# Expert blocks: 16 of 512 routed rows and 3 of 256 in place of 19 of 512

## The diff under test

The list now has two parts: 16 blocks of 512 rows and 3 of 256. Rows of an expert are counted in units of 256; pairs of units go to the large blocks first, odd units fill the rest of the 16, and the remainder goes to the 3 small ones. All loops of the experts stage take their sizes from `ROWS` and `SUBS`. Constants of the list are made early. The number of pieces (19 x 12) and of weight transfers stays.

```diff
-ROUTED_TILES = (2 * T + EXPERTS * 511) // 512
+FULL, SINGLE = 16, 3
+ROUTED_TILES = FULL + SINGLE
+UNIT = 256
+UNITS = T // UNIT
...
+                    step(dve.tensor_reduce(total, over[:], AX_X, ALU.add))
+                    step(dve.tensor_reduce(pairs, over[:].rearrange("p e (k two) -> p e k two", two=2)[:, :, :, 1], AX_X, ALU.add))
+                    sums_before(up_pairs, pairs)
+                    step(dve.tensor_scalar(up_pairs, up_pairs, float(FULL), None, ALU.min))
+                    step(dve.scalar_tensor_tensor(out=odd, in0=pairs, scalar=-2.0, in1=total, op0=ALU.mult, op1=ALU.add))
+                    sums_before(up_odd, odd)
...
+                    dve.tensor_copy(tile_b[:], blk[:, 0]).then_inc(listed, 1)
...
-    TB = 512
+    TILES = ROUTED_TILES
+    TB = 2 * UNIT
     TT = TB // P
-    TILES = ROUTED_TILES
+    ROWS = [TB] * FULL + [UNIT] * SINGLE
+    SUBS = [n // P for n in ROWS]
+    BEFORE = [sum(SUBS[:i]) for i in range(TILES + 1)]
...
-                    for t in range(TT):
+                    for t in range(SUBS[i]):
                         pool.indirect_dma_start(out, bass.IndirectOffsetOnAxis(ap=ids[:, i % 2, t:t + 1], axis=0),
...
-                            mm = pe.matmul(pu[:, j % RING, :], wr[:, a, j % WRING, c, :], xb[:, i % 2, b, c, :],
+                            mm = pe.matmul(pu[:, j % RING, 0:ROWS[i]], wr[:, a, j % WRING, c, :], xb[:, i % 2, b, c, 0:ROWS[i]],
...
-                    for t in range(TT):
+                    for t in range(SUBS[i]):
                         if q == 0 and i >= 1:
-                            pe.wait_ge(summed, TT * (i - 1) + t + 1)
+                            pe.wait_ge(summed, BEFORE[i - 1] + t + 1)
...
-                        dve.tensor_copy(hr[:, HI, j % RING], hs[:, j % RING]).then_inc(h_hi, 1)
+                        n = ROWS[i]
+                        dve.tensor_copy(hr[:, HI, j % RING, 0:n], hs[:, j % RING, 0:n]).then_inc(h_hi, 1)
                         dve.wait_ge(h_hi, j + 1)
-                        dve.tensor_tensor(hr[:, LO, j % RING], hs[:, j % RING], hr[:, HI, j % RING].bitcast(F32),
+                        dve.tensor_tensor(hr[:, LO, j % RING, 0:n], hs[:, j % RING, 0:n], hr[:, HI, j % RING, 0:n].bitcast(F32),
                                           ALU.subtract).then_inc(h_lo, 1)
```

More of the change, by code:

```diff
@@ L1009, in window @@
         count = s.sb("count", [P, 32])
+        under = s.sb("under", [P, EXPERTS + 1, EXPERTS])
+        step_i = s.sb("step_i", [P, TILES])
+        spare = s.sb("spare", [P, TILES])
+        e_unit = s.sb("e_unit", [P, EXPERTS])
         counts = s.sb("counts", [P, EXPERTS])
[L1011 to L1014, removed]
+        steps = s.sb("steps", [P, UNITS])
+        over = s.sb("over", [P, EXPERTS, UNITS])
+        units = s.sb("units", [P, 4, EXPERTS])
+        summed_to = s.sb("summed_to", [P, EXPERTS + 1, EXPERTS])
+        upto = s.sb("upto", [P, 4, EXPERTS + 1])
+        key = s.sb("key", [P, 2, EXPERTS])
         ge = s.sb("ge", [P, TILES, EXPERTS + 1])
-        blk = s.sb("blk", [P, 3, TILES])
+        pair = s.sb("pair", [P, TILES, EXPERTS])
+        blk = s.sb("blk", [P, 2, TILES])
         m0 = s.ps("m0", [P, 512])
@@ L1045, in window @@
         xg_out = [s.sem(f"xg_out{i}") for i in range(RS)]
+        const_step = s.sem("const_step")
         counted, listed = s.sem("counted"), s.sem("listed")
@@ L1171, in _ @@
                 pool.memset(ms[:, 0, :], 0.0)
-                pool.memset(te[:, 0:1], 0.0)
-                pool.memset(ge[:, :, EXPERTS:EXPERTS + 1].rearrange("p i e -> p (i e)"), 0.0)
                 pool.memset(row[:, :, TOKEN:XW], 0.0)
@@ L1532, in place, with list_constants, step_c @@
                     dve.wait_ge(placed, k + 1)
-                def list_tiles():
-                    step(dve.tensor_copy(count[:], count_i[:]))
-                    step(dve.tensor_scalar(steps[:], count[:, 0:8], 512.0, None, ALU.mult))
+                def list_constants():
+                    made_of = [0]
+                    def step_c(ins):
+                        ins.then_inc(const_step, 1)
+                        made_of[0] += 1
+                        dve.wait_ge(const_step, made_of[0])
+                    step_c(dve.tensor_copy(count[:], count_i[:]))
+                    step_c(dve.tensor_scalar(steps[:], count[:, 0:UNITS], float(UNIT), None, ALU.mult))
+                    step_c(dve.tensor_scalar(e_unit[:], count[:, 0:EXPERTS], float(UNITS), None, ALU.mult))
+                    step_c(dve.tensor_tensor(under[:], count[:, 0:EXPERTS + 1].rearrange("p (e o) -> p e o", o=1).broadcast_to(
+                        [P, EXPERTS + 1, EXPERTS]), count[:, 0:EXPERTS].rearrange("p (o j) -> p o j", o=1).broadcast_to(
+                        [P, EXPERTS + 1, EXPERTS]), ALU.is_gt))
+                    step_c(dve.tensor_scalar(step_i[:, 0:FULL], count[:, 0:FULL], 2.0, None, ALU.mult))
+                    step_c(dve.tensor_copy(step_i[:, FULL:TILES], count[:, 0:SINGLE]))
+                    step_c(dve.tensor_scalar(spare[:], step_i[:], -1.0, float(EXPERTS * UNITS), ALU.mult, ALU.add))
@@ new lines, in list_tiles, with sums_before @@
+                def list_tiles():
+                    def sums_before(to, v):
+                        step(dve.tensor_tensor(summed_to[:], under[:], v.rearrange("p (o j) -> p o j", o=1).broadcast_to(
+                            [P, EXPERTS + 1, EXPERTS]), ALU.mult))
+                        step(dve.tensor_reduce(to, summed_to[:], AX_X, ALU.add))
+                    total, pairs, odd, fulls = (units[:, k] for k in range(4))
+                    up_pairs, up_odd, up_full, up_single = (upto[:, k] for k in range(4))
@@ L1537, in list_tiles @@
                     dve.wait_ge(counted, 1)
                     step(dve.tensor_copy(counts[:], m0[:, 0:EXPERTS]))
-                    step(dve.tensor_tensor(over[:], counts[:].rearrange("p (e o) -> p e o", o=1).broadcast_to([P, EXPERTS, 8]),
-                                           steps[:].rearrange("p (o k) -> p o k", o=1).broadcast_to([P, EXPERTS, 8]),
+                    step(dve.tensor_tensor(over[:], counts[:].rearrange("p (e o) -> p e o", o=1).broadcast_to([P, EXPERTS, UNITS]),
+                                           steps[:].rearrange("p (o k) -> p o k", o=1).broadcast_to([P, EXPERTS, UNITS]),
@@ L1541, in list_tiles @@
                                            ALU.is_gt))
[L1542 to L1555, removed]
@@ L1556, in list_tiles @@
-                    step(dve.tensor_reduce(blk[:, 1, :], own[:], AX_X, ALU.add))
-                    step(dve.tensor_tensor(blk[:, 1, :], count[:, 0:TILES], blk[:, 1, :], ALU.subtract))
-                    step(dve.scalar_tensor_tensor(out=blk[:, 0, :], in0=blk[:, 0, :], scalar=8.0, in1=blk[:, 1, :],
-                                                  op0=ALU.mult, op1=ALU.add))
-                    step(dve.tensor_scalar(blk[:, 1, :], count[:, 0:TILES], cx[:, EXPERTS:EXPERTS + 1], None, ALU.is_ge))
@@ new lines, in list_tiles @@
+                    step(dve.tensor_reduce(pairs, over[:].rearrange("p e (k two) -> p e k two", two=2)[:, :, :, 1], AX_X, ALU.add))
[3 more added lines that the diff above has]
+                    sums_before(up_odd, odd)
+                    step(dve.tensor_scalar(up_odd, up_odd, up_pairs[:, EXPERTS:EXPERTS + 1], None, ALU.add))
@@ new lines, in list_tiles @@
+                    step(dve.tensor_scalar(up_odd, up_odd, float(FULL), None, ALU.min))
+                    step(dve.tensor_scalar(up_odd, up_odd, up_pairs[:, EXPERTS:EXPERTS + 1], None, ALU.subtract))
+                    step(dve.tensor_tensor(up_full, up_pairs, up_odd, ALU.add))
+                    step(dve.tensor_tensor(fulls, up_full[:, 1:EXPERTS + 1], up_full[:, 0:EXPERTS], ALU.subtract))
+                    step(dve.scalar_tensor_tensor(out=odd, in0=fulls, scalar=-2.0, in1=total, op0=ALU.mult, op1=ALU.add))
@@ new lines, in list_tiles @@
+                    step(dve.tensor_scalar(odd, odd, 0.0, None, ALU.max))
+                    sums_before(up_single, odd)
+                    for up_to, a, n in ((up_full, 0, FULL), (up_single, FULL, SINGLE)):
+                        step(dve.tensor_tensor(ge[:, a:a + n], count[:, 0:n].rearrange("p (i o) -> p i o", o=1).broadcast_to(
+                            [P, n, EXPERTS + 1]), up_to.rearrange("p (o e) -> p o e", o=1).broadcast_to([P, n, EXPERTS + 1]), ALU.is_ge))
+                    step(dve.tensor_tensor(own[:], ge[:, :, 0:EXPERTS], ge[:, :, 1:EXPERTS + 1], ALU.subtract))
@@ new lines, in list_tiles @@
+                    step(dve.tensor_tensor(pair[:], own[:], count[:, 0:EXPERTS].rearrange("p (o e) -> p o e", o=1).broadcast_to(
+                        [P, TILES, EXPERTS]), ALU.mult))
+                    step(dve.tensor_reduce(blk[:, 0], pair[:], AX_X, ALU.add))
+                    step(dve.tensor_copy(tile_e[:], blk[:, 0]))
```

(58 more changed lines are left out.)

## What the kernel has to compute

```python
scores = einsum('bsd,de->bse', x, gate_w) + gate_b      # 4 x 1024 tokens, d = 384, 4 experts
probs = softmax(scores)
topk_vals, topk_idx = top_k(probs, 2)
mask = sum(one_hot(topk_idx, 4), axis=-2)
masked = probs * mask
masked = masked / (sum(masked, -1) + 1e-09)
h = gelu(einsum('bsd,edh->ebsh', x, w1) + b1)           # hidden size 1536
y = einsum('ebsh,ehd->ebsd', h, w2) + b2
out = einsum('bse,ebsd->bsd', masked, y)
```

## Baseline

| What | Value |
|---|---|
| Time, median of 3 (lowest to highest) | 3639.67 us (3636.85 to 3639.68) |
| The profiled execution, its span | 3640.13 us, 3638.4 us |
| Granted TensorE clock, share of full | 0.956 over the span; 1.00 in 2624 to 3572 us |
| TensorE busy in 2624 to 3572 us | 936.76 of 948 us |
| GpSimd, VectorE busy there | 511.45, 535.61 us |
| Last instruction of the list starts | 2593.75 us |
| Last indirect write of rows starts | 2597.19 us |
| First weight transfer of the experts is issued | 2607.20 us |

### One profiled run, no edit

The page is one execution under the profiler, slowest core; times in us unless marked ns, Lnnn a source line. Parts: engine busy times, 40 slices in busy tenths (PEclk is TensorE's granted clock), DMA queues, the critical chain, the costliest instruction groups (busy, mean ns, idle before and its releaser), DMA issues. The chain is left out here.

```text
span 3638.4 us, 68526 instructions
## 1 busy us (share of the span) xinstructions
PE 3329.4 (92%) x25838; PEld 2471.1 (68%) x25838; DVE 1925.2 (53%) x3734; ACT 1526.5 (42%) x3151; POOL 1638.8 (45%) x1272
## 2 busy tenths in 40 slices
PE   7968999999999999999969999999599999999998
PEld 6934666666666565656645656566388888888887
DVE  5234656565656566655634344434455555555554
ACT  2125556565656556544614545456222222222221
POOL 0005445363636354644622334344455545555554
PEclk9978999999999999988979999999699999999999
DMA  5376373746455463724230001111335444544452
GB/s 188 126 190 183 108 188 93 188 111 159 136 153 138 144 153 132 166 62 98 75 84 29 27 27 52 45 36 54 115 109 138 123 127 111 137 125 126 116 134 63
DMA packets 346471, 415.69 MB, mean 114 GB/s; under 512 B 87432, under 2 KB 307832, under 8 KB 343088
## 3 DMA queue, kind: packets, MB, share of 16 engines
q1 hardware_dynamic: 331104, 383.50, 37.4%
q0 software_dynamic: 15040, 27.80, 4.3%
HBM read 287.92 MB, written 151.95 MB: 121 GB/s over the span
## 5 line engine op out<-in xcount | busy, mean ns | idle before, releaser
L1814 POOL TENSOR_TENSOR wr<-stage,wr 128x768 fp32r<-128x768 f32 x228 | 431.5, 1939 | 450.1 <-DVE wr L1925 450.1
L752 POOL TENSOR_TENSOR pr<-ug,wt 128x768 f32<-128x768 f32 (+5 forms) x192 | 243.3, 1267 | 646.8 <-DVE wt L784 324.0
L1866 PE MATMUL pd<-wr,hr 128*128 128x384 f32 x2736 | 519.1, 338 | 10.9 <-DVE yo L1946 10.7
L1854 PE MATMUL pu<-xb,wr 128*128 128x512 f32 x2052 | 518.4, 397 | 1.4 <-DVE xb L1938 1.4
L1866 PEld LDWEIGHTS pd<-wr,hr 128*128 128x128 f32 x2736 | 486.1, 188 | 35.6 <-issue 17.6
L1906 ACT ACTIVATE hs<-pu,b1e 128x512 f32<-128x512 f32 x228 | 157.1, 689 | 661.9 <-PE pu L1854 661.9
L1854 PEld LDWEIGHTS pu<-xb,wr 128*128 128x128 f32 x2052 | 381.0, 189 | 72.1 <-DVE xb L1938 1.8
L907 ACT ACTIVATE pt<-ptp 128x512 f32<-128x512 f32 x512 | 274.5, 587 | 356.2 <-PE ptp L646 356.0
L791 DVE CUSTOM_DVE_ANT_0 pr<-ps_s,pr 128x1024 f32<-128x1024 f32 x256 | 312.8, 1224 | 184.3 <-PE ps_s L633 174.7
L748 POOL TENSOR_TENSOR pr<-ug,wt 128x32 f32<-128x32 f32 (+5 forms) x192 | 245.0, 1276 | 272.4 <-PE rtp L661 266.2
L1962 DVE CAST hr<-hs 128x512 fp32r<-128x512 f32 x228 | 181.4, 796 | 330.4 <-ACT hs L1906 330.0
(11 more groups left out here) (232 smaller groups left out, 5522.9 us busy)
## 6 DMA issues: line engine op xcount, KB each, us to landing
stage<-in_w SPq DMA_DIRECT2D x456, 192.0 KB, 2.6
ug<-us SPq DMA_DIRECT2D x1024, 60.0 KB, 2.2
us<-kk SPq DMA_DIRECT2D x96, 480.0 KB, 2.5
xg<-blank SPq DMA_DIRECT2D x132, 196.0 KB, 3.0
tvx<-tve SPq DMA_DIRECT2D x120, 192.0 KB, 3.4
xr<-xg SPq DMA_DIRECT2D x19, 784.0 KB, 4.5
qg<-qs SPq DMA_DIRECT2D x128, 96.0 KB, 2.8
us<-pt SPq DMA_DIRECT2D x16, 480.0 KB, 2.6
```

Source lines behind the costliest of these rows:

```text
L1814: pool.tensor_tensor(wr[:, LO, j % WRING], stage[:, j % SRING], wr[:, HI, j % WRING].bitcast(F32), ALU.subtract).then_inc(w_lo, 1)
L1854: mm = pe.matmul(pu[:, j % RING, :], wr[:, a, j % WRING, c, :], xb[:, i % 2, b, c, :], start=(n == 0), stop=(n == 3 * CT - 1))
L1866: mm = pe.matmul(pd[:, t, 0:C], hr[:, a, j % RING, t * P:(t + 1) * P], wr[:, b, j % WRING, CT:2 * CT, :], start=(q == 0 and n == 0), stop= ...
```

## Expected

The prediction took the DVE and GpSimd weight-split loop to bound the short blocks: 96 + 12 + 9 = 117 us against 154.5, 37 less, and 3.7 less at the end, giving 3599 us, 8 in 10 between 3578 and 3618.

## Timing with the edit

The edit saved 1.4% of the run time.

The kernel takes 3584.61 us (median of 4, 3574.17 to 3585.61) beside 3638.26 us for the kernel before (3634.64 to 3639.68): a ratio of 0.9856, 95% interval 0.9830 to 0.9881, so 53.7 us less.

What follows compares the result with a forecast made beforehand.

Steps and rivals of the forecast that it cites:

- TensorE halves, but does not set the time: Experts stage, blocks of 256 rows: TensorE needs 2.1 us a piece, but the loop of about 3.0 us sets the time.
- the full saving of 77 us: Three short blocks: what TensorE alone would save, 3 x 25.8 us at 2.1 us a piece; not expected to be reached.
- The bound becomes the loop of cast and subtraction: Short blocks: DVE and GpSimd take turns over the weight split, 3.40 us a piece with 512 rows, roughly 3.0 with 256.
- The sum: Three short blocks: 32 pieces at 3.0 us, scatters and last four pieces, 96 + 12 + 9 = 117 us against 154.5.
- 12 us for the scatters: Eight scatters issued by GpSimd inside the three blocks cost 14.8 us, of which some 3 cover DVE work.
- 9 for the last four pieces: End of the three blocks: weights run four pieces ahead, so the last four pieces go at 2.1 us each.
- The gain: Three last blocks: 117 us against 154.5, a gain of 37, and 3.7 us more at the kernel's end.
- The end: Behind the last block: the last scatter falls from four to two, 3.7 us less, as it ends the kernel.
- The list is free: List of blocks: 13 more small DVE steps, some 3 us, hidden as it ends 12 us before the stage's first weights.
- The fall of the clock: Short blocks, strongest way to no gain: TensorE's clock falls to half, 4.2 us a piece, about 3643 us; "same" had 0.03.

## Review

### Why the prediction was right, and where its terms were off

**The main cause.** The gain is the shorter work of the last three blocks, and the turn-taking of VectorE and GpSimd over the weights limits it. With the new list and all blocks of 512 rows the kernel took 3634.7 us, ratio 0.9992 (0.9976 to 1.0008) to the kernel before; with the three blocks of 256 it took 3584.6, ratio 0.9856 (0.9830 to 0.9881). In the profiles the three blocks fell from 160.5 to 114.9 us, and what follows the last matmul from 16.8 to 11.7.

**TensorE halves, but does not set the time: right.** The prediction had 2.1 us a piece for TensorE and refused the full saving of 77 us. The rows show 1.07 + 1.04 us. With one pass of three left in the second product of the short blocks the kernel took 3582.9 us and the three blocks 109.3, 5.6 us less, though 36 pieces then had 0.7 us less TensorE work, 25 us in all.

**The bound becomes the loop of cast and subtraction: right.** The step said that VectorE's work on SBUF that meets GpSimd's 1.84 us subtraction ends behind it, so that a piece costs the sum of both, about 3.0 us. Inside the blocks it measured 3.00 or 2.67, and 2.90 on average over all intervals without a scatter: the shorter one occurs where the cast of the hidden values slips in ahead of the subtraction. With GpSimd's subtraction cut to a sixth of each piece (0.47 us; the rest of the low part kept old values) the pieces came at TensorE's 2.11, the three blocks took 94.3 us and the kernel 3566.6. GpSimd's 1.84 us alone would fit under 2.11, and with the whole subtraction done by VectorE (0.96 us) the three blocks took 101.3 us and the kernel 3575.8, so it is the turn-taking that costs, not the subtraction itself. The Trainium skill, page "SBUF — State Buffer", section "SBUF: two separate sides", says that VectorE and GpSimd share a pair of SBUF ports as an exclusive lock, held for a whole instruction, and counts a VectorE operation with two SBUF inputs among those that need it beside a GpSimd operation that reads SBUF, and also one in a 2-port mode, which it says a cast can enter. By that rule the subtraction of the hidden values has to wait, and the cast where it runs in such a mode; the trace agrees, with 1.81 us for a cast that takes 0.28 where it begins first, and 1.97 for a subtraction that takes 0.43.

**The sum: 117 us for the three blocks, 114.9 measured, in part by luck.** The prediction added 32 pieces at 3.0 us, 12 us for the scatters and 9 for the last four pieces. From GpSimd's subtraction of the fourth piece of block 16 to that of the last piece there are 32 intervals, and they took 106.3 us in place of 96 + 12 = 108: 28 of 2.90 on average (81.25 us), three with a group of scatters (18.23 us, which is 18.23 - 3 x 2.90 = 9.5 above the pace, in place of 12), and one of 6.81 us in which the weights came late, 3.9 above the pace. That late start was not in the prediction, and the other two terms, each a little too high, made up for it. What lies before and behind the 32 intervals took 8.6 us in place of 9.

**The gain: 53.7 us in place of 41.** The gain in the three blocks was undercounted by 8 us (45.6 against 37). Two of them come from the sum above, 114.9 in place of 117. The other six are on the side of the kernel before, 160.5 us in place of 154.5: the stretch holds two second products of block 15 as well, 2 x 2.10 us, and one set of turns less than three blocks have (1.3 us), and TensorE waited in it for 2.3 us, which the prediction left out; together 4.2 - 1.3 + 2.3 = 5.2 us. After the change the same two second products fall into the late start of the loop. The end gave 5.1 us in place of 3.7, as two of the sums, 0.54 us each, go with the scatters. These make 9.5 of the 13 us; the other 3.5 us are within the spread of the runs.

**What the block starts cost: not in the prediction.** The queue that brings the weights also loads the next block's rows and biases, and stands until the last Gelu of the block two before. Nothing was issued from 3442.75 to 3455.39 us. Blocks of 512 cover most of it, since the four pieces ahead last 4 x 4.18 = 16.7 us there and half of that in the short blocks: at the start of block 16 TensorE waited 1.90 us before the change and 3.41 after. With a third bias buffer for the last two blocks the kernel took 3579.6 us and the short blocks 110.7, 4.2 less. With both the buffer and the smaller subtraction they took 88.8 us. TensorE's own work there is 36 x 2.11 us, 4.2 for the second products of the two last pieces of block 15 and 1.3 of turns, 81.5 in all. So of 33.4 us that the short blocks take beyond TensorE's work, the loop stands for 20.6 and the held queue, once the loop is out of the way, for 5.5. The other 7.3 were not isolated. In the run with both changes TensorE was idle for 4.1 us (88.8 less 84.7 busy), and its longest wait there, 2.2 us, was for the low part of a piece that stood on GpSimd behind the four scatters of block 15.

**The list is free: right.** Its last instruction ended at 2594.8 us in the profile, and the first transfer of the experts was issued at 2604.81; the run with the new list and all blocks of 512 shows no cost. The prediction had the list end 12 us ahead of the first transfer; its table of the kernel before gives 13.2, and after the change it is 10.0.

**The fall of the clock: only in short stretches.** The prediction's way to no gain had TensorE at half clock through the short blocks. The granted clock was 0.90 over the three blocks, and between 0.83 and 0.91 in stretches of 20 us. With levels of 1.2 and 2.4 GHz alone, 0.90 is an estimated fifth of the 114.9 us at the lower one, in five stretches, each at or behind a wait of TensorE of 2.36 to 4.40 us: it was 0.57 in 3467 to 3471 us and 0.50 in 3506.8 to 3510.8, behind waits of 3.41 and 4.40 us, and 1.00 in 3471 to 3478. A second product took 2.26 us behind the second of these waits in place of 1.21. What these stretches cost was not isolated. With the smaller subtraction the granted clock was 0.96, so the 20.6 us of that run hold both the loop's waits (TensorE idle for 8.2 us in place of 20.1) and 8.7 us by which the same matmuls were busy for less. With one pass of three the clock was 0.86 and the three blocks were shorter all the same, so the clock did not set their pace.

### What to carry to other kernels

When a block is halved, list what does not halve: here the weights of each piece, their split on two engines that here took turns, and the loads ahead of a block. The work that was hidden under the long block becomes the bound, so the gain is read from its loop. Then work out the time before by the same bounds as the time after: what the block ahead still has to do inside the stretch, and the waits at the block starts. A queue that brings data in order should not stand at a buffer that could have one copy more.

### What was not expected of the hardware

- A VectorE cast of 128x256 took 0.28 us where it began first and 1.81 where the GpSimd subtraction did, and whether it began just ahead of that subtraction or behind decided between a period of 2.67 and one of 3.00 us for the same instructions.
- VectorE's 128x768 subtraction took 0.96 us and GpSimd's 1.84, so for this operation the engine that already made the casts and splits was still the better place: 101.3 against 114.9 us for the short blocks.
- TensorE's wait of 4.40 us was followed by 4 us at half clock (0.50, so 1.2 GHz, in 3506.8 to 3510.8), so a wait at a block's start was paid for once more.
